# The first attention: groups of eight heads, the shared values held stationary in two column strips, the output projection folded in

### Which function is being tuned?

```python
x = x + _L0_attn_a_ref(_layernorm(x), Wq, Wkv, Wout, bout, rel_emb)
...
B, N, D = x.shape                 # 2, 1024, 128
h, dh = (HEADS, DIM_HEADS)        # 16, 64
scale = dh ** (-0.5)
bias_scale = dh ** 0.5
q = (x @ Wq).reshape(B, N, h, dh).transpose(0, 2, 1, 3) * scale
kv = x @ Wkv
k, v = (kv[..., :dh], kv[..., dh:])
sim = jnp.einsum('bhid,bjd->bhij', q, k)
...
bias = rel_emb[rp_bucket]
sim = sim + bias.transpose(2, 0, 1)[None] * bias_scale
sim = jnp.where(causal[None, None], -jnp.finfo(sim.dtype).max, sim)
attn = jax.nn.softmax(sim, axis=-1)
out = jnp.einsum('bhij,bjd->bhid', attn, v)
out = out.transpose(0, 2, 1, 3).reshape(B, N, h * dh)
return out @ Wout + bout
```

### What does the change do?

The unit of work becomes a group: eight heads of one batch and one query tile, 32 groups, of query tiles in the same mixed order. Within a tick TensorE forms the scores of one head of group g and works on part of group g-1 and g-2.

- Queries are projected for a group at a time (four products of 128 columns), copied to `raw` by ScalarE, and split in high and low parts by ScalarE and GpSimd.
- Exponentials of all eight heads of a group stay in SBUF. For each key block four even heads are transposed into one PSUM bank, which ScalarE copies, and four odd heads into another, which VectorE copies. The values (64 columns) are then the stationary operand in a column strip of their own, 0 to 63 for even and 64 to 127 for odd heads, and 512 columns of transposed exponentials move past them. The result in PSUM is already transposed.
- The inverses of the row sums are widened by GpSimd, transposed by TensorE and copied by ScalarE, and one VectorE product scales all eight heads of the group.
- The output projection of a group follows in the same loop, and VectorE adds it to `X`; the stage `project_out` is gone, and `bout` is added by GpSimd.
- All query weights and the bias of all heads lie in SBUF from the start; TensorE and VectorE wait for these tables before the first group.
- The last columns that get the bias are 256, 384 or 512 wide, and with more than 640 columns the extreme of the first 512 is taken once their scores are there.
- Three PSUM banks are handed round between transposes, queries, inverses and projection. The loops are written out in full instead of as a loop in the program.

The diff, cut to its core (removed lines of the old function are left out; they stand above):

```diff
-def attention(nc, name, is_a, hu, KS, V, O_all, QS, ident, window, xnT, wq_dram, bias_dram, QS4, hmask, late=None):
...
+def attention_a(nc, name, xnT, wq, KH, KL, Vd, bias_near, woa, X, ident, loaded, biased, copies, beside):
+    HS = 8
+    SETS = BATCH * A_HEADS // HS
+    GROUPS = SETS * QT
+    UNITS = GROUPS * HS
+    RING, SLOTS_S = 3, 3
+    QAT, RAT, YAT = 2, 5, 3
+    MIXED = (4, 2, 5, 0, 6, 1, 7, 3)
+    scale = -(A_DH ** -0.5)
     OWN = [slice(0, A_DH), slice(A_DH, P)]
+    def tile(g):
+        return MIXED[g % QT]
+    def steps(g):
+        return tile(g) + 1
+    def place(g):
+        n = g // QT
+        return n // 2, n % 2
+    def near_cols(g):
+        n = P * steps(g)
+        return n - BANK if n - BANK >= BIAS_W else min(n, BIAS_W)
+    def steps_at(g, j):
+        return [i for i in range(steps(g)) if 1 + i * (HS - 1) // steps(g) == j]
+    TICKS = [(g, j) for g in range(GROUPS + 1) for j in range(HS)] + [(GROUPS + 1, j) for j in range(4)]
...
+        bank = [ph.psum(f"slot{i}", [P, BANK]) for i in range(SLOTS_S)]
+        o_ps = ph.psum("o", [P, BANK])
+        QS = [[ph.sb(f"QS{i}{c}", [P, BLK, P], F32R) for c in "ab"] for i in range(2)]
+        raw = [ph.sb(f"raw{i}", [P, BANK]) for i in range(2)]
+        prob = [ph.sb(f"prob{i}", [P, HS, SEQ]) for i in range(2)]
+        pts = [[ph.sb(f"pts{c}{i}", [P, BANK]) for i in range(RING)] for c in "ab"]
...
+            def queries(g):
+                b, s = place(g)
+                dst = open_slot(slot["q", g])
+                at = 1 + tile(g) * P
+                for jj in range(BLK):
+                    w = (s * BLK + jj) * 2 * A_DH
+                    ins = nc.tensor.matmul(dst[:, jj * P:(jj + 1) * P], wq[:, w:w + 2 * A_DH], xnT[:, b, at:at + P],
+                                           start=True, stop=True)
+                ins.then_inc(slot_filled, 1)
+            def scores(g, j):
+                b, s = place(g)
+                qt, t = tile(g), g * HS + j
+                if t >= 2:
+                    pe.wait_ge(exp_done, t - 1)
+                if j == 0:
+                    pe.wait_ge(queries_ready, 2 * (g + 1))
                 for c0 in range(0, P * (qt + 1), BANK):
                     w = max(min(BANK, P * (qt + 1) - c0), 2 * P)
                     at = b * SEQ + c0
+                    for k, part in enumerate((KH, KL)):
+                        ins = nc.tensor.matmul(score[t % 2][:, c0:c0 + w], QS[g % 2][j % 2][:, j // 2, :],
+                                               part[:, at:at + w], start=k == 0, stop=k == 1)
+                    if k == 1 and c0 + BANK < P * (qt + 1):
+                        ins.then_inc(first_done, 1)
                 ins.then_inc(qk_done, 1)
+            def turn(g, i, half):
+                dst = open_slot(slot["ab"[half], (g, i)])
+                if i == 0:
+                    pe.wait_ge(exp_done, (g + 1) * HS)
+                for jj in range(BLK):
+                    ins = nc.tensor.transpose(dst[:, jj * P:(jj + 1) * P], probs(g)[:, 2 * jj + half, i * P:(i + 1) * P], ident[:, :])
+                ins.then_inc(slot_filled, 1)
+            def values(g, i):
+                b, s = place(g)
+                k = step_no[g, i]
+                pe.wait_ge(moved_a, k + 1)
+                pe.wait_ge(moved_b, k + 1)
+                if i == 0 and g >= 1:
+                    pe.wait_ge(scaled, g)
+                for half in range(2):
+                    ins = nc.tensor.matmul(o_ps[OWN[half], :], Vd[:, b * QT + i, OWN[half]], pts[half][k % RING][:, :],
+                                           start=i == 0, stop=i == steps(g) - 1, tile_position=(0, half * A_DH))
+                ins.then_inc(summed, 1)
+            def spread_inverse(g):
+                dst = open_slot(slot["r", g])
+                pe.wait_ge(widened, g + 1)
+                for jj in range(BLK):
+                    ins = nc.tensor.transpose(dst[:, jj * P:(jj + 1) * P],
+                                              wide[g % 2][:, jj * P:(jj + 1) * P], ident[:, :])
+                ins.then_inc(slot_filled, 1)
+            def project(g):
+                b, s = place(g)
+                dst = open_slot(slot["y", g])
+                pe.wait_ge(scaled, g + 1)
+                if g == 0:
+                    pe.wait_ge(biased, 1)
+                for jj in range(BLK):
+                    ins = nc.tensor.matmul(dst[:, 0:P], OT[g % 2][:, jj * P:(jj + 1) * P], woa[:, s * BLK + jj, :],
+                                           start=jj == 0, stop=jj == BLK - 1)
+                ins.then_inc(slot_filled, 1)
+            pe.wait_ge(*loaded)
+            for g, j in TICKS:
+                if g == 0 and j == 0:
+                    queries(0)
+                if g < GROUPS:
+                    scores(g, j)
+                if j == 0 and g >= 2:
+                    values(g - 2, steps(g - 2) - 1)
+                if 0 < g <= GROUPS:
+                    for i in steps_at(g - 1, j):
+                        turn(g - 1, i, 0)
+                        turn(g - 1, i, 1)
+                        if i > 0:
+                            values(g - 1, i - 1)
+                    if j == RAT:
+                        spread_inverse(g - 1)
+                if g >= 2 and j == YAT:
+                    project(g - 2)
+                if g + 1 < GROUPS and j == QAT:
+                    queries(g + 1)
...
         @block.vector
+            def row_max(g, j):
+                b, s = place(g)
+                t, nk = g * HS + j, P * steps(g)
+                win = near_cols(g)
                 least = 3e38
+                if t >= HS:
+                    dve.wait_ge(exp_done, t - HS + 1)
+                dve.wait_ge(*((first_done, two_no[t] + 1) if nk - win == BANK else (qk_done, t + 1)))
                 if nk > win:
+                    least = m_far[:, j:j + 1]
+                    nc.vector.tensor_reduce(least, score[t % 2][:, 0:nk - win], AX.X, ALU.min).then_inc(far_done, 1)
+                    dve.wait_ge(far_done, far_no[t] + 1)
+                    dve.wait_ge(qk_done, t + 1)
+                near = score[t % 2][:, nk - win:nk]
+                nc.vector.tensor_tensor_reduce(out=near, in0=near, in1=bias_near[:, s * HS + j, BANK - win:], scale=1.0, scalar=least,
+                                               op0=ALU.add, op1=ALU.min, accum_out=m_all[:, j:j + 1]).then_inc(max_done, 1)
+            def move(g, i):
+                k, u = step_no[g, i], slot["b", (g, i)]
+                dve.wait_ge(slot_filled, u + 1)
+                if k >= RING:
+                    dve.wait_ge(summed, k - RING + 1)
+                nc.vector.tensor_copy(pts[1][k % RING][:, :], bank[u % SLOTS_S][:, :]).then_inc(moved_b, 1)
+            def invert(g):
+                dve.wait_ge(exp_done, (g + 1) * HS)
+                if g >= 2:
+                    dve.wait_ge(widened, g - 1)
+                nc.vector.reciprocal(rinv[g % 2][:, :], rowsum[g % 2][:, :]).then_inc(inverted, 1)
+            def scale_sums(g):
+                dve.wait_ge(summed, steps_before[g + 1])
+                dve.wait_ge(spread, g + 1)
+                if g >= 2:
+                    dve.wait_ge(slot_filled, slot["y", g - 2] + 1)
+                nc.vector.tensor_tensor(OT[g % 2][:, :], o_ps[:, :], R[g % 2][:, :], ALU.mult).then_inc(scaled, 1)
+            def add(g):
+                b, s = place(g)
+                u = slot["y", g]
+                dve.wait_ge(slot_filled, u + 1)
+                if g == 0:
+                    dve.wait_ge(biased, 1)
+                if s:
+                    dve.wait_ge(added, g - QT + 1)
+                x = X[:, b * QT + tile(g), :]
+                nc.vector.tensor_tensor(x, x, bank[u % SLOTS_S][:, 0:P], ALU.add).then_inc(added, 1)
+            dve.wait_ge(*loaded)
+            for g, j in TICKS:
+                if g < GROUPS:
+                    row_max(g, j)
+                if j == 0 and g >= 2:
+                    scale_sums(g - 2)
+                if 0 < g <= GROUPS:
+                    for i in steps_at(g - 1, j):
+                        move(g - 1, i)
+                    if j == 1:
+                        invert(g - 1)
+                if g >= 2 and j == YAT:
+                    add(g - 2)
...
         @block.scalar
+            def copy_queries(g):
+                u = slot["q", g]
+                act.wait_ge(slot_filled, u + 1)
+                if g >= 2:
+                    act.wait_ge(queries_ready, 2 * (g - 1))
+                nc.scalar.activation(raw[g % 2][:, :], bank[u % SLOTS_S][:, :], ACT.Copy, scale=scale).then_inc(copied, 1)
+            def high_queries(g, half):
+                own = OWN[half]
+                act.wait_ge(copied, g + 1)
+                if g >= 2:
+                    act.wait_ge(qk_done, (g - 1) * HS)
+                nc.scalar.activation(QS[g % 2][half].rearrange("p j q -> p (j q)")[own, :], raw[g % 2][own, :], ACT.Copy).then_inc(high_done, 1)
+            def exp(t):
```

(184 more changed lines are left out.)

231 lines of the change are left out of this document (27 added, 204 removed).

### Where does the old version spend its time?

One profiled execution on the slowest core, in us unless ns is written; L12 is line 12 of the kernel. 1 busy time (PEld: TensorE's weight loads), 2 busy tenths in 40 slices (PEclk: granted clock), 3 DMA queues, 4 the chain that ended last, 5 costly groups with the idle time before them and its releaser, 6 DMA issues. The chain is left out here.

```text
span 1432.5 us, 24478 instructions
## 1 busy us (share of the span) xinstructions
PE 1119.5 (78%) x7998; PEld 869.3 (61%) x7998; DVE 903.9 (63%) x2527; ACT 579.4 (40%) x1104; POOL 270.8 (19%) x361
## 2 busy tenths in 40 slices
PE   4898989999898989999925330487999999997090
PEld 2688878888788878889925330363544444444070
DVE  4577767776676767776141259959877777764121
ACT  2554545554454445554311020026255555554020
POOL 0000000000000000000023332438444444420414
PEclk9899999999899999999957765669899999998585
DMA  4000000000000000002013200000000000000252
GB/s 148 15 10 10 6 10 10 10 10 5 11 10 11 10 6 10 9 9 61 1 47 112 88 4 0 0 1 1 1 1 1 1 1 2 1 1 1 64 149 66
DMA packets 44728, 32.73 MB, mean 23 GB/s; under 512 B 9920, under 2 KB 40400, under 8 KB 44624
## 3 DMA queue, kind: packets, MB, share of 16 engines
q1 hardware_dynamic: 40080, 22.06, 5.4%
q0 software_dynamic: 2816, 6.30, 1.4%
q10 hardware_dynamic: 1728, 3.15, 0.7%
HBM read 24.12 MB, written 9.46 MB: 23 GB/s over the span
## 5 line engine op out<-in xcount | busy, mean ns | idle before, releaser
L294 PE MATMUL attn_a_o<-Vd,attn_a_pts 128*128 128x128 f32 x2304 | 306.6, 280 | 9.3 <-DVE attn_a_pts L402 9.3
L294 PEld LDWEIGHTS attn_a_o<-Vd,attn_a_pts 128*128 128x128 f32 x2304 | 286.2, 197 | 16.8 <-DVE attn_a_pts L402 10.1
L417 ACT ACTIVATE attn_a_prob<-attn_a_score,attn_a_m_all 128x640 f32<-128x640 f32 (+7 forms) x256 | 188.9, 739 | 115.8 <-DVE attn_a_m_all L345 112.5
L714 DVE TENSOR_REDUCE attn_b_least<-attn_b_slot 128x1 f32<-128x512 f32 (+3 forms) x384 | 194.8, 552 | 59.0 <-PE attn_b_slot L632 39.6
L781 ACT ACTIVATE attn_b_probT<-attn_b_st 128x1024 f32<-128x1024 f32 (+1 forms) x192 | 145.2, 808 | 146.6 <-PE attn_b_st L656 145.3
L309 PE MATMUL attn_a_pt<-tab,attn_a_prob 128*128 128x128 f32 x1152 | 176.1, 279 | 29.8 <-DVE QSa L377 27.1
L1017 POOL DMA_INDIRECT to_experts<-xn,slot x32 | 31.3, 978 | 753.3 <-POOLq L79 744.2
L309 PEld LDWEIGHTS attn_a_pt<-tab,attn_a_prob 128*128 128x128 f32 x1152 | 137.1, 143 | 51.8 <-DVE QSa L377 35.0
L263 PE MATMUL attn_a_score<-KH,QSa 128*128 128x512 f32 (+2 forms) x384 | 159.7, 416 | 11.0 <-DVE QSa L377 6.2
L338 DVE TENSOR_REDUCE attn_a_m_far<-attn_a_score 128x1 f32<-128x384 f32 (+2 forms) x192 | 119.3, 621 | 67.8 <-PE attn_a_score L263 56.2
L446 ACT ACTIVATE attn_a_pts<-attn_a_pt 128x512 f32<-128x512 f32 x128 | 76.4, 597 | 179.0 <-PE attn_a_pt L309 179.0
(11 more groups left out here) (197 smaller groups left out, 1520.2 us busy)
## 6 DMA issues: line engine op xcount, KB each, us to landing
moe_experts_w<-in_L_ffn_w_dram SPq DMA_DIRECT2D x20, 256.0 KB, 2.7
attn_a_bt<-bias_by_query_and_key SPq DMA_DIRECT2D x32, 128.0 KB, 2.0
moe_experts_w<-in_L_ffn_w_dram ACTq DMA_DIRECT2D x12, 256.0 KB, 3.8
bias_by_query_and_key<-bias_by_distance SPq DMA_DIRECT2D x1, 2048.0 KB, 9.6
moe_experts_xe<-to_experts POOLq DMA_DIRECT2D x16, 128.0 KB, 2.7
from_experts<-moe_experts_ye SPq DMA_DIRECT2D x16, 128.0 KB, 3.9
attn_a_wq<-in_L_attn_a_Wq_dram SPq DMA_DIRECT2D x16, 64.0 KB, 1.9
to_experts<-setup_zero SPq DMA_DIRECT2D x1, 1024.0 KB, 7.2
```

Source lines behind the costliest of these rows:

```text
L294: ins = nc.tensor.matmul(o_ps[k % 2][:, 0:P], pts[i % NSLOT][:, (blk % BLK) * P:(blk % BLK + 1) * P], V[:, b * QT + blk, :], start=blk == ...
L417: nc.scalar.activation(prob[j % 4][:, 0:nk], score[j % 2][:, 0:nk], ACT.Exp, bias=m_all[:, r:r + 1], scale=-1.0, accum_out=rowsum[:, r:r + ...
L714: nc.vector.tensor_reduce(least[m // PER % 2][:, c, a, qt:qt + 1], bank[u % SLOTS_S][:, 0:w], AX.X, ALU.min).then_inc(slot_free, 1)
```

### How long did it take before?

| | |
|---|---|
| three runs, median (lowest to highest) | 1433.94 us (1432.63 to 1434.8) |
| profiled execution: own time, span of the trace | 1434.14 us, 1432.5 us |
| granted TensorE clock, mean over the span | 0.889 of full speed |
| busy share of the span: TensorE, its weight loads, VectorE, ScalarE, GpSimd | 78%, 61%, 63%, 40%, 19% |
| first query projection of the attention starts | 36.55 us |
| last row sum of the attention is divided out | 672.70 us |
| layer norm of the first experts starts on VectorE | 716.87 us |

### What happened to the run time?

New time over old: 0.9276, so faster.

| | before | after |
|---|---|---|
| median (lowest to highest), us | 1434.37 (1432.63 to 1440.62) | 1331.22 (1327.22 to 1336.74) |
| ratio of the runs, 95% interval | | 0.9276 (0.9232 to 0.932) |
| span of the profiled execution, us | 1432.5 | 1328.3 |
| granted TensorE clock, mean | 0.889 | 0.884 |
| layer norm of the first experts starts, us | 716.87 | 609.00 |

The kernel became 7.2% faster, 103 us. In the traces the first attention with its projection is done 107.9 us earlier; 3.7 us of that are lost again behind it, less than the 9.5 us by which runs of the changed kernel differ.

The account below looks back on a forecast made before the run. TensorE was taken to bound the first attention: 680 - 144 - 44 + 31 + 17 + 4 = 544 us, plus 22 us of waits, 566 us, 114 less. Forecast 1320 us, between 1285 and 1370.

Parts of the forecast that it names:

- the product with the values: First attention: 2,304 instructions, 288 us together, become 144 steps of 1.0 us, 144 us together: 144 us less.
- TensorE bounds the stage: First attention: TensorE is the bound, 184.5 of 200 us busy, against VectorE 143.6 and ScalarE 101.6.
- the value product runs in two strips side by side: Product with the values: two strips run at once, so a step with 512 columns takes about 1.0 us.
- The output projection is moved, not saved: Projection stage of 44 us goes; 31 us of products and 17 us of transposes for inverses come into the loop.
- 22 us of new waits on top of the old ones: First attention: 22 us added to 544 us for the score chain and the start waiting for tables, 566 us.
- VectorE and ScalarE become tight, some 400 us each: First attention after the change: VectorE, with 99 us of copies, estimated at 400 us, and ScalarE as much.
- The chain of scores, extreme and exponential sets the pace: Groups scoring seven or eight blocks, transposing one or two: this chain with two buffers sets the pace; within the 22 us.
- The start waits for all tables: Start of the first attention: it waits for all tables; part of the 22 us added.
- The way in which it could have become slower: First attention: strips one after the other, 2.0 us a step, TensorE idle a third: 1640 us in all; slower 0.04.

Follow-up runs that it names:

- a control: The changed kernel, but ScalarE makes both high parts of the queries right behind the copy of the raw queries, with the bank free after the copy: 1347.45 us.

### Why was the prediction right, and which of its terms were not?

The measured 1331 us lies in the forecast range of 1285 to 1370 us and near the forecast 1320 us. The kernel became faster mainly because the product with the values now runs in two column strips side by side: it fell from 247.9 to 147.3 us of TensorE's time. The order of the causes was right, but that the number came so near is in good part luck: two sizes in the sum, the product with the values (43 us too much gain) and the waits (35 us too many), were wrong in opposite directions and nearly cancelled.

- **TensorE bounds the stage: right.** It was busy 184.5 of 200 us before and 189.8 of 200 us after. With three quarters of the output projection left out, which took 23.8 us of TensorE's busy time away, the kernel took 1313.02 us, 18 us less than the changed one.
- **The main cause: the value product runs in two strips side by side.** Four instructions of 512 columns, two strips and two passes, take 1.01 us from the first start to the next work; the forecast was 1.0 us from four strips of the second attention that took 1.06 us. With the two strips made one in all steps but the first of each group (112 of 144), the same instructions took 1.86 us a step and the kernel 1416.25 us, 85 us of the 103 us gone. The value products took 247.9 us before, 147.3 us after and 241.6 us in that run, where 32 steps still ran side by side. With all steps on one strip they would take an estimated 144 times 1.86, or 268 us. So longer moving rows per stationary load bring nothing by themselves: before, 2,304 instructions moved 128 columns each, after, 576 move 512 each, the same 294,912 columns in all, and on one strip they would have cost 20 us more. Running side by side takes an estimated 121 us off that, which leaves the gain of 101 us. The Trainium skill's page "TensorE: Matmul & The Clock Gate", Part 3 on packing small matmuls, states that matmuls on different column tiles of the array run concurrently; this trace agrees, with starts 0.01 us apart.

  One rival was not tried. The kernel before moved 128 columns per product, the values twice, and VectorE read only 64 of the result. What its product takes with 64 moving columns no run here shows, so nothing says that the strips are the cheapest way to this gain.
- **The size of that term: wrong.** The forecast was 144 us less; it was 101 us. The time after was right (144 forecast, 147.3 measured). The time before was not: I divided the 1.50 us of a row of twelve instructions by twelve, 0.125 us each, and took 288 us. But the row's duration includes the output of the last one. The next instruction starts earlier, as the timeline of the kernel before shows here:

```profile
136.70 1.73 PE L294 MATMUL attn_a_o<-Vd,attn_a_pts 128*128 128x128 f32 x14
138.18 0.48 PE L263 MATMUL attn_a_score<-KH,QSa 128*128 128x512 f32 x1
```

  Fourteen take 1.48 us, 0.106 us each, and all 2,304 took 247.9 us. The Trainium skill's page "Perfetto Trace Analysis" warns in its opening that matmul busy time is a bad metric because matmuls are pipelined; this trace agrees: the busy times of the groups before (306.6 us for the values, 176.1 us for the transposes, 159.7 and 135.1 us for the scores) alone add to 777 us, in a stage of 680 us.
- **The output projection is moved, not saved: right.** The forecast took 44 us of a stage away and put 48 us back, 31 us for the products and 17 us for transposes of the inverses. By starts the two parts took 29.6 and 14.0 us before, and 31.1 and 13.6 us in the loop. The separate stage had kept TensorE nearly full, so folding it in could bring only its waits, about 1 us. The query projections, forecast to grow by 4 us, stayed as they were (30.4 and 29.9 us).
- **22 us of new waits on top of the old ones: wrong.** The sum started from the old stage and so kept its 51 us of idle time, and then added more. TensorE's idle time instead fell to 38 us. In the old kernel 33 us of it were waits for the low parts of the queries, which VectorE formed from PSUM, and 9 us waits for its copies. In the new one ScalarE copies the queries out at once, spreads the high parts over later ticks, and GpSimd forms the low parts. What of this counts was tried from both sides. In the new kernel, holding the bank until the low parts are there costs 42 us over a control (1389.92 against 1347.45 us), making both high parts at once costs 16 us (1347.45 against 1331.22 us), and two banks instead of three cost 10 us. In the old kernel, freeing the bank early brings nothing (1436.6 us): the waits move on to VectorE's copies. So in the old kernel the early free bank was not enough, in a run that also gave ScalarE 18 us more work. That the low parts had to leave VectorE as well is my reading of its timeline and not shown: neither relieving VectorE alone in the old kernel nor giving the low parts back to VectorE in the new one was tried.
- **VectorE and ScalarE become tight, some 400 us each: too high.** They were busy 363.9 and 355.1 us of the stage's 572. VectorE's load fell, in the window from 200 to 400 us from 143.6 to 132.7 us; ScalarE's rose from 101.6 to 128.3 us. Neither was near the limit.
- **The chain of scores, extreme and exponential sets the pace in groups that score seven or eight blocks and transpose one or two: borne out only in small part.** Waits of the scores for an exponential are there, 29.2 us, but spread over all groups: 0.7 to 1.3 us in a group of each of the eight kinds. The two kinds named have the longest, 1.3 and 1.1 us, which makes 9.5 of the 29.2 us in a quarter of the groups. The pairing of long and short tiles was not changed in a run, so what it is worth stays open; the kernel before had the same order.
- **The start waits for all tables: right, and small.** TensorE stood 6.6 us before its first query projection, against 3.0 us for the first weights before, and the first scores start at 45.5 us instead of 42.8 us.
- **The way in which it could have become slower** (strips one after the other and 200 us of the stage idle) did not come true in either half. Even with one strip in 112 of 144 steps the kernel took 1416.25 us, still less than before: TensorE's idle time in the stage was 33 us there.

The sum as measured: 101 us from the value product, 13 us from less waiting, 6 us lost on the rest (transposes, scores and projections), which makes 108 us in the stage; some 4 us fewer in the whole program, within the spread of runs.

### What carries over to other kernels?

Where one operand has 64 columns or fewer and is shared, make it the stationary one in a strip of its own and let the large operand move: two products can then run at a time, and the transposed result may suit the next product. The gain is in the two at a time; on one strip the swapped product would have taken an estimated 268 us, more than the 247.9 us of what it replaced. The Trainium skill's page "TensorEngine Tiling (Array Packing)", under "When to Use Tiling", recommends this swap with column tiling for a streaming side of 64 or less; here the two together took the product from 247.9 to 147.3 us.

Price a group of matmuls by the distance from start to start, not by duration, and say of each baseline how much idle time it already holds before adding new waits to it. When a wait goes, look at what its engine does next: a freed bank brought nothing (1436.6 us) in a kernel where the same in-order engine still had the same work in its queue.

### What did the runs show of the hardware?

Two strips of 64 columns and four strips of 32 columns take nearly the same time for 512 moving columns in fp32: 1.01 us to the next start for the four instructions here, 1.00 us to the next start (1.06 us in duration) for the eight in the second attention. On one strip the first product takes 0.91 us and both take 1.86 us, so in a step with two strips, at 1.01 us, the second product costs 0.10 us.
